# Layer 1's weighted values cut into five parts that stand between the score products, one step later, over six slots of exponentials

### Which function is being tuned?

```python
q = split_heads(jnp.einsum('bsd,kd->bsk', x, q_proj_weight))
k = split_heads(jnp.einsum('bsd,kd->bsk', x, k_proj_weight))
v = split_heads(jnp.einsum('bsd,kd->bsk', x, v_proj_weight))
scale = jnp.float32(head_size) ** (-0.5)
scores = jnp.einsum('bhtc,bhkc->bhtk', q, k) * scale
causal = jnp.tril(jnp.ones((S, S), dtype=bool))
scores = jnp.where(causal, scores, -jnp.inf)
attn = jax.nn.softmax(scores, axis=-1)
out = jnp.einsum('bhtk,bhkc->bhtc', attn, v)
out = out.transpose(0, 2, 1, 3).reshape(B, S, d_k)
return jnp.einsum('bsv,dv->bsd', out, o_proj_weight)
```

### What does the change do?

The weighted values of a block are no longer one run of 16 matmuls at the end of a step. They are cut into five parts of 256, 256, 384, 256 and 128 columns (of four heads each): the first two stand in step `e = 2h + 3`, the other three in step `e = 2h + 4`, each ahead of the key scores of a phase. The copy, the transposition and the normalisation of the block follow one step later than before, the transposition of the maxima and of a finished sequence moves from the edges of a step to its middle, and ACT copies at the start of a step or after its second phase. The exponentials have six slots; the two new ones lie over `pparts`, space that the packing DMAs have read by then. The loop has two more steps. The sums are the same.

```diff
-PT_SLOTS = 4
+PT_SLOTS = 6
+PT_LOW = 4
 PT_WIDTH = 12 * P
 UNIT = 2 * I1
 UNITS = TILES // 2
 TAIL = PAIRS1 - LAG
-STEPS = PAIRS1 + LAG + 3
+STEPS = PAIRS1 + LAG + 5
+BLOCKS = PAIRS1 // 2
+VALUE_PARTS = (((0, 0, 256),), ((0, 256, 512),), ((1, 128, 512),), ((2, 256, 512),), ((3, 384, 512),))
...
-        pT1 = take(PT_SLOTS * 2 * PT_WIDTH).rearrange("p (s a n) -> p s a n", s=PT_SLOTS, a=2)
+        low = take(PT_LOW * 2 * PT_WIDTH).rearrange("p (s a n) -> p s a n", s=PT_LOW, a=2)
+        high = arena[:, PART_AT:PART_AT + (PT_SLOTS - PT_LOW) * 2 * PT_WIDTH].rearrange("p (s a n) -> p s a n", a=2, n=PT_WIDTH)
+        pT1 = [low[:, i, :, :] for i in range(PT_LOW)] + [high[:, i, :, :] for i in range(PT_SLOTS - PT_LOW)]
...
             def drain_values(e):
-                if e >= 3 and e % 2 == 1:
-
-                    h = (e - 3) // 2
+                if e >= 5 and e % 2 == 1:
+
+                    h = (e - 5) // 2
                     act.wait_ge(s("pv_ps"), h + 1)
                     if h >= 1:
                         act.wait_ge(s("oaugT_ps"), h)
                     act.activation(oaug, pE[:, 0, :], ACT.Copy).then_inc(s("oaug_done"), 1)
-                if e >= 10 and e % 8 == 2:
-
-                    b = (e - 10) // 8
+
+            def drain_tokens(k):
+                e = k - LAG
+                if e >= 12 and e % 8 == 4:
+
+                    b = (e - 12) // 8
                     act.wait_ge(s("onT_ps"), b + 1)
                     act.activation(on1T, pE[:, 1, :], ACT.Copy).then_inc(s("onT_done"), 1)
+                if k % 8 == 0 and 1 <= k // 8 <= BATCH:
+                    b = k // 8 - 1
+                    act.wait_ge(s("nmT_ps"), b + 1)
+                    if b >= 2:
+                        act.wait_ge(s(f"nm_packed{b - 2}"), 96)
+                    act.activation(nmT[:, b % 2, :], nmT_bank, ACT.Copy).then_inc(s("nmT_done"), 1)
 
             def exponentials_causal(e):
 
-                slot = pT1[:, e % PT_SLOTS, :, :]
+                slot = pT1[e % PT_SLOTS]
+                if e == PT_LOW:
+
+                    for b in range(BATCH):
+                        act.wait_ge(s(f"packed{b}"), PACKED)
                 if e >= PT_SLOTS:
                     act.wait_ge(s("pv_ps"), (e - PT_SLOTS) // 2 + 1)
                 for p, (lo, hi) in enumerate(PHASES):
                     for a in range(2) if e < TAIL else ():
                         act.wait_ge(s("e_ps"), 6 * e + 2 * p + a + 1)
                         act.activation(slot[:, a, lo:hi], pB[:, a, 0:hi - lo], ACT.Exp).then_inc(s("e_done"), 1)
-                    if p == 0:
-                        yield
+                    if p < 2:
+                        yield p
...
+                drain_values(e)
+                for p in exponentials_causal(e) if probs else ():
+                    if p == 0 and 3 <= k < UNITS + 3:
                         hidden_copied(k, 1)
-                    drain_values(e)
+                    if p == 1:
+                        drain_tokens(k)
                 if not probs:
-                    drain_values(e)
-                if k % 8 == 0 and 1 <= k // 8 <= BATCH:
-                    b = k // 8 - 1
-                    act.wait_ge(s("nmT_ps"), b + 1)
-                    if b >= 2:
-                        act.wait_ge(s(f"nm_packed{b - 2}"), 96)
-                    act.activation(nmT[:, b % 2, :], nmT_bank, ACT.Copy).then_inc(s("nmT_done"), 1)
+                    drain_tokens(k)
...
+            def weighted_values(e, p):
+
+                n = p - 1 if e % 2 else p + 2
+                h = (e - 3) // 2 if e % 2 else (e - 4) // 2
+                if n < 0 or not 0 <= h < BLOCKS:
+                    return
+                b, hg = divmod(h, GROUPS)
+                if n == 0:
+                    pe.wait_ge(s("e_masked"), 4 * h + 4)
+                    if h >= 1:
+                        pe.wait_ge(s("oaug_done"), h)
+                    else:
+                        pe.wait_ge(s("pv_zero"), 1)
+                for kt, lo, hi in VALUE_PARTS[n]:
+                    for j in range(4):
+                        at = PT_AT[kt] + lo - kt * P
+                        mm = pe.matmul(pE[32 * j:32 * j + DH1 + 1, 0, lo:hi], v_aug[:, b * TPB + kt, 4 * hg + j, :],
+                                       pT1[(2 * h + j // 2) % PT_SLOTS][:, j % 2, at:at + hi - lo],
+                                       start=(n == 0), stop=(n == 4))
+                if n == 4:
+                    mm.then_inc(s("pv_ps"), 1)
+
+            def transposed_values(k):
+
                 e = k - LAG
-                maxima, probs = k < PAIRS1, 0 <= e < PAIRS1
-                if k == 0:
-
-                    pe.wait_ge(s("ffn_added"), 2 * LAYERS * BATCH)
-                    pe.wait_ge(s("xqT_done"), BATCH)
-                    pe.wait_ge(s("proj_done"), 2 * BATCH)
-                if e >= 10 and e % 8 == 2:
-
-                    b = (e - 10) // 8
+                if e >= 5 and e % 2 == 1 and (e - 5) // 2 < BLOCKS:
+                    h = (e - 5) // 2
+                    b, hg = divmod(h, GROUPS)
+                    pe.wait_ge(s("oaug_done"), h + 1)
+                    if h >= 1:
+                        pe.wait_ge(s("on_done"), h)
+                    if hg == 0 and b >= 1:
+                        pe.wait_ge(s("out_done"), b)
+                    pe.wait_ge(s("nmT_done"), min(k // 8, BATCH))
+                    for i in range(TPB):
+                        mm = pe.transpose(pE[:, 1, i * P:(i + 1) * P], oaug[:, i * P:(i + 1) * P], identf[:, :])
+                    mm.then_inc(s("oaugT_ps"), 1)
+
+            def normalised_values(k):
+
+                e = k - LAG
+                if e >= 12 and e % 8 == 4:
+                    b = (e - 12) // 8
                     pe.wait_ge(s("on_done"), 4 * (b + 1))
                     for i in range(TPB):
                         mm = pe.transpose(pE[:, 1, i * P:(i + 1) * P],
                                           on1[:, b % 2, i, :, :].rearrange("p h c -> p (h c)"), identf[:, :])
                     mm.then_inc(s("onT_ps"), 1)
+
+            def rounded_maxima(k):
+
+                e = k - LAG
+                if k % 8 == 0 and 1 <= k // 8 <= BATCH:
+
+                    b = k // 8 - 1
+                    pe.wait_ge(s("nm_l"), b + 1)
+                    if b == 0:
+                        pe.wait_ge(s("down_added"), 5)
+                    if e >= 6:
+                        pe.wait_ge(s("on_done"), (e - 4) // 2)
+                    for i in range(TPB):
+                        mm = pe.transpose(nmT_bank[:, i * P:(i + 1) * P], nm_parts[:, i, :, :].rearrange("p a h -> p (a h)"), identb[:, :])
+                    mm.then_inc(s("nmT_ps"), 1)
+
+
+            for k in range(STEPS):
+                e = k - LAG
+                maxima, probs = k < PAIRS1, 0 <= e < PAIRS1
+                if k == 0:
+
+                    pe.wait_ge(s("ffn_added"), 2 * LAYERS * BATCH)
+                    pe.wait_ge(s("xqT_done"), BATCH)
+                    pe.wait_ge(s("proj_done"), 2 * BATCH)
                 if maxima and k % 8 == 0:
                     pe.wait_ge(s(f"packed{k // 8}"), PACKED)
                 if probs and e % 8 == 0:
                         elif k >= 1 or p >= 1:
                             pe.wait_ge(s("m_done"), 4 * k + (0, 1, 3)[p])
                         query_scores(k, p)
+                    if u % 2 == 0:
+                        weighted_values(e, u // 2)
                     if probs and u % 2 == 0:
                         p = u // 2
                         for a in range(2):
                             elif 6 * e + 2 * p + a >= 2:
                                 pe.wait_ge(s("e_done"), 6 * e + 2 * p + a - 1)
                             key_scores(e, p, a)
+                    if u == 2:
+                        normalised_values(k)
+                        if k > 8:
+                            rounded_maxima(k)
+                    if u == 4:
+                        transposed_values(k)
                     if u in (3, 4) and 3 <= k < UNITS + 3:
 
                         t = 2 * (k - 3) + u - 3
                             mm = pe.matmul(pE[:, 1, (2 + t % 2) * P:(3 + t % 2) * P], hqT[0:m, t % 2, j, :], wdT[0:m, j, :],
                                            start=(j == 0), stop=(j == 2))
                         mm.then_inc(s("down_ps"), 1)
-                if 2 <= e <= PAIRS1 and e % 2 == 0:
-
-                    h = (e - 2) // 2
-                    b, hg = divmod(h, GROUPS)
-                    pe.wait_ge(s("e_masked"), 2 * e)
-                    if h >= 1:
-                        pe.wait_ge(s("oaug_done"), h)
-                    else:
-                        pe.wait_ge(s("pv_zero"), 1)
...
+                if k == 8:
+                    rounded_maxima(k)
+                if e >= 12 and e % 8 == 4:
+                    b = (e - 12) // 8
                     pe.wait_ge(s("onT_done"), b + 1)
                     for i in range(TPB):
```

(32 more changed lines are left out.)

### What did one profiled run look like?

How to read it: one execution, slowest core, us unless ns; L and a number is a source line. 1 busy time by engine, 2 the same in 40 slices (tenths; PEclk the granted TensorE clock), 3 DMA queues, 4 the chain that set the end, 5 groups by cost and what they waited for, 6 DMA issues and landing times.

```text
span 795.7 us, 11984 instructions
## 1 busy us (share of the span) xinstructions
PE 658.0 (83%) x4505; PEld 381.2 (48%) x4505; DVE 558.7 (70%) x888; ACT 441.6 (55%) x719; POOL 316.9 (40%) x224
## 2 busy tenths in 40 slices
PE   3559999997889689999987998677867889888775
PEld 2136767675444357676765444333544333323232
DVE  5798999994265579999972487949996665646201
ACT  3839999994212479999972143331223654545663
POOL 4445766660030557666622334214462221111221
PEclk9869999999899899999999999869997896979998
DMA  6400000000000000000000002450000000000000
GB/s 191 121 1 1 1 1 2 1 2 1 1 0 0 2 1 1 1 2 1 1 2 2 0 1 59 108 143 8 0 1 3 1 4 1 1 3 1 30 14 14
DMA packets 17188, 14.48 MB, mean 18 GB/s; under 512 B 6210, under 2 KB 15212, under 8 KB 17132
## 3 DMA queue, kind: packets, MB, share of 16 engines
q1 hardware_dynamic: 17132, 13.73, 6.1%
HBM read 6.19 MB, written 1.05 MB: 9 GB/s over the span
## 4 chain that ended last, share of the span: by engine, by line
PE 35%; DVE 12%; issue 6%; ACT 5%; SPq 2%; DMA 1%; POOL 1%; POOLq 0%; ACTq 0%; DVEq 0%
PE pE L1466 6%; DVE nm L977 4%; ACT arena L628 3%; PE pC L1264 3%; PE pB L1374 2%; SPq L320 2%; PE pB L1220 2%; PE pE L1303 2%; PE pC L1185 1%; PE pA L1196 1%; PE pE L1189 1%; PE pB L1274 1%; PE pE L1245 1%; PE pA L1288 1%; PE pA L1289 1%
## 5 line engine op out<-in xcount | busy, mean ns | idle before, releaser
L369 POOL TENSOR_TENSOR arena<-arena 128x512 f32<-128x512 f32 x64 | 85.3, 1354 | 117.4 <-ACT arena L565 63.4
L378 POOL TENSOR_TENSOR rn<-ss,mhalf 128x16 f32<-128x16 f32 x32 | 104.8, 3274 | 14.5 <-DVE ss L848 11.5
L628 ACT ACTIVATE arena<-pB 128x512 f32<-128x512 f32 x132 | 63.1, 531 | 55.0 <-PE pB L1374 53.2
L977 DVE TENSOR_REDUCE nm<-pA 128x2 f32<-128x1024 f32 (+2 forms) x82 | 65.0, 814 | 18.9 <-PE pA L1363 18.2
L1264 PEld LDWEIGHTS pC<-arena 128*128 128x128 f32 x512 | 61.4, 195 | 17.3 <-ACT arena L525 17.1
L1264 PE MATMUL pC<-arena 128*128 128x128 f32 x512 | 66.5, 284 | 2.7 <-ACT arena L525 2.6
L424 POOL TENSOR_SCALAR_AFFINE_SELECT arena<-arena 128x256 f32<-128x256 f32 x32 | 13.0, 406 | 126.9 <-ACT arena L628 100.0
L977 DVE TENSOR_REDUCE nm<-pC 128x2 f32<-128x1024 f32 (+3 forms) x46 | 36.9, 823 | 31.3 <-PE pC L1363 31.3
L1374 PE MATMUL pB<-arena 64*128 64x512 bf16 (+1 forms) x196 | 44.6, 342 | 16.8 <-ACT arena L628 11.1
L1220 PE MATMUL pB<-identf,arena 128*128 128x128 f32 x256 | 37.6, 294 | 23.5 <-DVE arena L884 22.7
L521 ACT ACTIVATE arena<-pB 64x512 f32<-64x512 f32 x64 | 37.8, 591 | 31.1 <-PE pB L1220 30.4
(11 more groups left out here) (231 smaller groups left out, 1533.8 us busy)
## 6 DMA issues: line engine op xcount, KB each, us to landing
arena<-arena SPq DMA_DIRECT2D x48, 128.0 KB, 2.4
arena<-wqkv SPq DMA_DIRECT2D x2, 768.0 KB, 5.2
x_tok<-x SPq DMA_DIRECT2D x4, 256.0 KB, 4.2
out<-lru_out SPq DMA_DIRECT2D x4, 256.0 KB, 2.3
arena<-w SPq DMA_DIRECT2D x2, 341.0 KB
rope_sb<-rope SPq DMA_DIRECT2D x1, 512.0 KB, 4.7
arena<-wo SPq DMA_DIRECT2D x2, 256.0 KB
arena<-nmT SPq DMA_DIRECT2D x24, 8.0 KB
```

Source lines behind the costliest of these rows:

```text
L369: pool.tensor_tensor(ropeA[:, v].rearrange("p (h d) -> p h d", h=HEADS), raw[:, g % 2, v].rearrange("p (h d) -> p h d", h=HEADS), table[:, ...
L378: pool.tensor_tensor(rn[:, g % 2, :], ss[:, g % 2, :], mhalf[:, :], ALU.pow).then_inc(s("rn_done"), 1)
L628: act.activation(slot[:, a, lo:hi], pB[:, a, 0:hi - lo], ACT.Exp).then_inc(s("e_done"), 1)
L977: dve.tensor_reduce(nm[:, b % 2, qt, 2 * r:2 * r + 2], max_pair(k, p)[:, :, lo:hi], AX.X, ALU.max, negate=True).then_inc(s("m_done"), 1)
```

### How fast was the old version?

| | before |
|---|---|
| median of 3 runs | 799.59 us (799.53 to 800.03) |
| the profiled execution's own time | 797.41 us |
| its span in the profile | 795.7 us |
| PE busy | 658.0 us (83%) |
| DVE busy | 558.7 us (70%) |
| ACT busy | 441.6 us (55%) |
| POOL busy | 316.9 us (40%) |
| L1466, weighted values, matmuls | 44.9 us, 512 of them |
| L1374, key scores, matmuls | 44.6 us, 196 of them |
| L628, exponentials before the tail | 63.1 us, 132 of them |

### What happened to the run time?

New time over old: 0.9669, so faster.

The changed kernel takes 772.21 us (770.38 to 773.41) against 799.81 us for the kernel before beside it; the ratio is 0.9669, with a 95% interval of 0.9632 to 0.9706. It is faster by 3.3%, 27.6 us between the two medians. The profiled execution took 773.41 us.

A forecast was written before the change was run, and what follows sets the result against it. The prediction took a chain from TensorE to ScalarE and back, with TensorE nearly always at work, to pace the loop from 627 to 787 us. Its sum was 799.6 - 11 - 7 - 3 + 1, about 780 us, range 768 to 791 us.

The forecast's parts named there:

- TensorE's waits of 27.4 us have room for the parts; 1.5 us of 2.34 us are hidden per block.: Loop: key scores' waits for exponentials, about 1.7 us per block, hide 1.5 us each; 16 us over 11 blocks before the tail.
- At the lower clock there are few waits to fill, so two thirds of it.: Blocks before the tail: at a granted clock of 0.78 or less, only two thirds of 16 us is gained, 11 us.
- 1.5 us in each of five blocks of the tail, 7 us.: Tail, which has no maxima: some 1.5 us should go in each of five blocks, 7 us saved.
- The maxima's DMA waits shorten by 1 us each.: Three DMA waits for the maxima: sending the maxima earlier shortens each by about 1 us, 3 us saved.
- About 1 us given back at the end.: Last block: its predecessor's transposes now stand in its path, costing about 1 us.
- The rival, a clock that stays low without long dense runs, 815 us,: Loop: weighted values cost 2.1 us more in each of 16 blocks, about 815 us; chance of slower by over 0.2%: 0.09.

### Why the time came out in the range, and for other reasons than forecast

**The main cause is the moves, not the cut.** The moves are that ScalarE copies a block at the start of its step and no longer between two phases of exponentials, and that the maxima and a finished sequence are transposed and copied in the middle of their steps. With nothing but the copies and transposes moved, the block in one run at its old step and in four slots, the kernel took 773.2 us, against 798.5 us for the kernel before beside it (ratio 0.9687) and 772.2 us for the whole change (ratio 0.9669). With six slots and the block, its copy, transposes and normalisation two steps later, and nothing else changed, it took 795.9 us (ratio 0.9966). Moves and later step together took 767.6 us with the block uncut at the end of an even step, 777.8 us uncut at the end of an odd step, and 772.2 us with the cut as well.

GpSimd's first mask of each step dates the steps in the traces; step n ends at its mask, a pair is an odd step and the even one behind it, and the tail is what lies between the masks of steps 21 and 31. The moves alone brought the stretch from step 2 to step 21 from 115.46 us down to 96.30 us, and the tail from 40.66 to 34.63 us. The traces read as follows in the stretch; no run tried the moves one by one on the kernel before:
- Each odd step fell from 6.12 to 5.72 us, because ScalarE no longer copies a block (0.60 us) between two phases of exponentials for which TensorE's banks wait, but while TensorE makes the next scores. Ten odd steps make 4.0 us.
- At the end of the first sequence, five steps (7 to 11) took 35.34 us before, 8.9 us over three odd and two even steps at their full-clock price; with the moves alone they took 26.63 us, 1.4 us over theirs. Of the 8.7 us less, 1.2 us is the three odd steps' share of the point above, and 7.5 us is left. The maxima are now transposed ahead of the block, so the six DMAs run while TensorE works on the block and the next step (in the kernel before, 5.4 us passed from the first one's issue to the end of TensorE's wait for them), and the 1.59 us for which TensorE waited at step 8 are gone; so is the 0.68 us wait ahead of the finished sequence's transposes. The second sequence gave 7.7 us in the same way, over six steps (15 to 20, 39.54 us before and 30.67 us with the moves). 4.0, 7.5 and 7.7 us make the 19.2 us.
- About half of the 7.5 us is the granted clock, by the following measure. In the kernel before it fell to 0.50 within a microsecond of the 1.59 us wait and stayed there for some 7 us, and again behind the finished sequence's transposes. Unread matmuls in those waits, with no wait shortened, held it at 1.00 through the first sequence and took the five steps from 35.34 to 31.26 us, 4.1 us. The Trainium skill, page "TensorE: Matmul & The Clock Gate", part 1, says that "the default state is throttled, and activity releases the throttle"; the trace agrees, since adding activity alone kept the clock at 1.00 from 630 to 711 us. At the second sequence the filling did not hold it, so there the split was not measured.

The 6.0 us of the tail were not taken apart. The clock is part of them: its mean there was 0.92 before and 1.00 with the moves alone.

**"TensorE's waits of 27.4 us have room for the parts; 1.5 us of 2.34 us are hidden per block."** The forecast took these waits for exponentials as spread over all 16 blocks, 1.7 us each; they are those of the 11 blocks before the tail alone (the exponentials of the tail are another line), about 2.5 us each. The size was nearly right for the whole and wrong for its cause: a pair at the full clock fell by 1.34 us, 0.39 us of which is the moved copy (10.16 to 9.77 us, the pair uncut) and 0.95 us the cut (9.77 to 8.82 us). Nine and a half pairs would make 9.0 us of the cut, but from step 2 to 21 it brought 5.2 us (93.36 to 88.18 us), in part because steps 8 and 16, which waited for nothing uncut, wait 1.3 us and 0.9 us for the DMAs again: the shorter steps cover less of them. The rest lies in the count of pairs, which is rough at both ends of the stretch. The profile's sum of waits was no guide to which piece of the change would use them.

**"At the lower clock there are few waits to fill, so two thirds of it."** This step failed. The forecast took the clock's falls as a given of the kernel. They came behind waits that the change shortened or removed, and none is left between 630 and 722 us. Pricing them as something that shrinks the gain, and not as something to be won, is the largest miss before the tail: 27.3 us came there against 13 us forecast (11 us, and 1 us for each of the two DMA waits there). Nor had the sum a term for moving ScalarE's copy out from between the exponentials, which brought 4.0 us of it.

**"1.5 us in each of five blocks of the tail, 7 us."** This step failed outright: the tail took 40.88 us against 40.66 us. Uncut, with the rest of the change kept, it took 32.92 us with the block at the end of an even step and 39.54 us at the end of an odd one. So the gain was to be had, and it hangs on where the values stand, not on the cut alone. The forecast had left out that the first part of a block must wait for ScalarE's copy of the block before (1.57 us in one case, 6.6 us in five waits). The key scores stand behind that part in TensorE's order, so they and the exponentials that need them wait too. With the key scores ahead of the parts in the tail alone, it took 34.58 us and the kernel 766.9 us. The granted clock, at 0.50 from 724 to 736 us in the changed kernel's profile, is part of these differences: its mean in the tail was 0.83 in the changed kernel, 1.00 in the uncut one with 32.92 us, 0.90 in the one with 39.54 us, and 0.95 with the key scores first. How much it is was not measured, nor why the block at the end of an odd step lost the tail's gain.

**"The maxima's DMA waits shorten by 1 us each."** The waits did shorten by nearly that in all, at step 8 from 1.59 to 1.30 us, at step 16 from 1.59 to 0.87 us and at step 24, in the tail, from 3.30 to 1.48 us. But putting the maxima back to the end of their step in the changed kernel cost 1.1 us in all (773.3 us), so the term of 3 us was too large as a piece of its own. What matters is the order in which the maxima, the block and the wait follow each other.

**"About 1 us given back at the end."** From the last step's mask to the end of the span 12.8 us became 13.5 us: 0.7 us.

**The rival, a clock that stays low without long dense runs, 815 us,** was the reverse of what happened before the tail: with the block cut into parts of 0.6 us, the clock held better than before. But so it did uncut, and in the tail it was lower with the cut (0.83) than before (0.92). The forecast of 780 us was 8 us too high, by a missed 14 us before the tail less 8 us in the tail that did not come, and some 1 to 2 us outside both. That the time still fell into the range is luck: two large misses, in opposite directions, stand behind it.

The cut's own worth stays small and open. Against the uncut block at the end of an even step it is 4.6 us slower, against the one at the end of an odd step 5.6 us faster; both are differences of medians whose ratios have overlapping intervals (0.9547 to 0.9687 and 0.9678 to 0.974, against 0.9632 to 0.9706). What is shown is that the other two pieces reach the changed kernel's time without it.

### What carries over to other kernels?

When a change bundles a large rearrangement with small moves of copies and transposes, run the small moves alone: here they were nearly the whole gain. Issue what starts a DMA ahead of the longest independent block, not behind it, and keep a drain out of the middle of the chain that it shares an engine with. A piece of filler work should have all its inputs ready when its turn comes; here one that waited 1.57 us for a copy, placed ahead of the key scores, held them and the exponentials up with it.

### What did the runs show that was not expected?

In a wait of TensorE of 1.58 or 1.59 us, or within a microsecond of its end, the granted clock fell from 1.00 to 0.50 (1.2 GHz), where a block took 3.9 to 4.5 us instead of 2.3 us; so it was twice in the kernel before and twice in the one with only the later step and the slots. The wait's length alone does not decide it: with the maxima late in the changed kernel, one wait of 1.71 us was followed by a fall and another of 1.71 us was not, and with the moves alone a wait of 2.31 us in the tail left the clock at 1.00. Unread matmuls in such waits, work that nobody needs, made the kernel before faster by 1.0% (ratio 0.9898, 0.9857 to 0.9938). And they moved the fall until the next thin place was filled too: with the DMA waits alone filled, the first fall came at 666 us instead of 656 us.
